# A gated delta-rule layer with an FFN: the gate projected inside the recurrence, and a close by two head pairs at a time

### Which function is being tuned?

```python
def layer(x):                       # x: (8, 2048, 1024) f32, H=16 heads of DH=64
    q, k, v, gate = (heads(x @ W.T) for W in (Wq, Wk, Wv, Wg))
    beta  = sigmoid(x @ Wb.T)
    alpha = exp(-exp(A_log) * softplus(x @ Wa.T + dt_bias))
    q, k = q / norm(q) / sqrt(DH), k / norm(k)
    def step(S, (k_t, q_t, v_t, beta_t, a_t)):
        S = S * a_t
        delta = (v_t - k_t @ S) * beta_t
        S = S + outer(k_t, delta)
        return S, q_t @ S
    ys = scan(step, 0, ...)         # over the 2048 rows
    ctx = rmsnorm(ys, norm_w) * silu(gate)
    return ctx @ Wo.T + bo
x = x + layernorm(layer(layernorm(x)))
# FFN: x and weight rounded to FP6 (E2M3) in blocks of 32 with a scale each
x = x + layernorm(mx_quantize(layernorm(x)) @ mx_quantize(weight).T + bias)
```

### What does the change do?

The gate is no longer projected in the first stage. That stage stores the turned x of each pair in place of the gate; the recurrence loads it again and projects the gate of pair q in slots 0 to 3 of the same pair (`gate`), where the products with the identity are left out. ScalarE applies Silu in slot 4 into a bf16 view of `s_yb`, and four transfers within SBUF place it by windows and head parity (`place_gate`). The norm weight is applied as a per-partition scale when the turned context is evicted. In `close` one transpose turns two head pairs (128x128), so `s_utk` holds two head pairs on its partition halves; the state rows (`sk2`, `sqk`) are stored per window in that order.

```diff
     for i in range(NPAIR):                                  # gpsimd, first stage
...
-            e.wait_ge(*pp_at(i, "g1"))
-            e.tensor_tensor(hd(s_g[:]), hd(s_g[:]), s_nw[:].unsqueeze(1).broadcast_to((128, H, DH)),
-                            ALU.mult).then_inc(*tick("gn", i))
...
             if i < NPAIR:                                   # tensor, first stage
-                for oh in range(2):
-                    project(i, "b", oh)
-                project(i, "g", 0)
+                project(i, "b", 0)
                 if i + 1 < NPAIR:
                     e.wait_ge(*at("xn", i + 1))
                     turn8(s_xn, (i + 1, "x"))
-                project(i, "g", 1)
+                project(i, "b", 1)
...
-            if slot not in (4, 11):                         # spread: useless products
+            if slot > 4 and slot != 11:
                 for n in range(2 - c % 2):
                     e.matmul(P_SU[:], s_idb[:], s_wo[:, n * 512:(n + 1) * 512], start=True, stop=True,
...
         def close(w):
             for rnd, bank in ((0, P_UT), (1, P_SU)):
-                for n in range(4):
-                    mm = e.transpose(bank[0:64, n * 128:(n + 1) * 128],
-                                     s_uh[:, b * 512 + (rnd * 4 + n) * 64:b * 512 + (rnd * 4 + n + 1) * 64],
-                                     s_idf[:])
+                for n in range(2):
+                    o = b * 512 + (rnd * 2 + n) * 128
+                    mm = e.transpose(bank[:, n * 128:(n + 1) * 128], s_uh[:, o:o + 128], s_idf[:])
                 mm.then_inc(*tick("ut%d" % rnd, w))
...
-            for rnd, bank in ((0, P_UT), (1, P_SU)):
-                e.wait_ge(*at("utk%d" % rnd, w))
-                if w + 1 < NW:
-                    for h in range(rnd * 8, rnd * 8 + 8):
...
+            for m in range(4):
+                if m % 2 == 0:
+                    e.wait_ge(*at("utk%d" % (m // 2), w))
+                if w + 1 < NW:
+                    if m == 2:
+                        order = ((2, 0), (3, 0), (0, 1), (1, 1), (2, 1), (3, 1))
+                    else:
+                        order = ((m, 0),) if m < 2 else ()
+                    for n, r in order:
+                        bank, r0 = (P_UT, P_SU)[r], r * 64
+                        for h2 in range(2):
+                            o = n * 128 + h2 * 64
+                            mm = e.matmul(bank[h2 * 64:(h2 + 1) * 64, n * 64:(n + 1) * 64],
+                                          s_lk2[r0:r0 + 64, b * 512 + o:b * 512 + o + 64],
+                                          s_utk[r0:r0 + 64, o:o + 64],
+                                          start=(n == 0), stop=True, skip_group_check=True)
...
+            for r in range(2):                              # the products into P_Y
...
+                if r == 0:
+                    mm.then_inc(*tick("yh", w))
+                    e.wait_ge(*at("yh", w))
...
+        def gate(p, n0, n1):
+            b = p % 2
+            if n0 == 0:
+                e.wait_ge(*at("lt%d" % b, p))
+            for n in range(n0, n1):
+                oh, fb = n // NP, n % NP
+                if fb == 0 and p > 0:
+                    e.wait_ge(*(at("gs", (0, oh)) if p == 1 else at("wor", (0, oh)) if p == 2 else at("ffr", (p - 3, oh))))
+                mm = e.matmul(P_PO[oh][:], s_lt[:, b * D + fb * 128:b * D + (fb + 1) * 128],
+                              s_wg[:, fb * D + oh * 512:fb * D + (oh + 1) * 512], start=(fb == 0), stop=(fb == 7))
+                if fb == 7:
+                    mm.then_inc(*tick("gf", (p, oh)))
+
+        GATE = (((0, 0), (0, 0), (0, 2)), ((2, 3), (3, 6), (6, 8)), ((8, 9), (9, 11), (11, 12)),
+                ((12, 13), (13, 15), (15, 16)))
...
             if q < NPAIR:                                   # post of TensorE
+                if slot < 4:
+                    gate(q, *GATE[slot][part])
...
-                for oh in range(2):                         # scalar, first stage
-                    e.wait_ge(*at("ppf", (i, "g" + str(oh))))
-                    if i > 0 and oh == 0:
-                        e.wait_ge(*at("st_g", j))
-                    e.activation(out=s_g[:, oh * 512:(oh + 1) * 512], in_=pp_bank(i, "g" + str(oh))[:],
-                                 func=AF.Silu).then_inc(*pp_done(i, "g" + str(oh)))
...
+            if q < NPAIR:                                   # post of ScalarE
+                if slot == 3:
+                    e.activation(out=s_sm[:, 216:217], in_=s_eps[:, 0:1], func=AF.Silu)
+                if slot == 4:
+                    if q > 0:
+                        e.wait_ge(*at("ctx", q - 1))
+                    for oh in range(2):
+                        e.wait_ge(*at("gf", (q, oh)))
+                        e.activation(out=s_gs[:, oh * 512:(oh + 1) * 512], in_=P_PO[oh][:], func=AF.Silu
+                                     ).then_inc(*tick("gs", (q, oh)))
+                if slot == 5:
+                    e.activation(out=s_sm[:, 216:217], in_=s_eps[:, 0:1], func=AF.Ln)
...
                 if c == 7:                                  # vector (scalar: utk0, 0:256)
-                    e.tensor_copy(s_utk[r0:r0 + 64, 512:1024], P_SU[0:64, :]).then_inc(*tick("utk1", w))
+                    e.tensor_copy(s_utk[:, 256:512], P_SU[:, 0:256]).then_inc(*tick("utk1", w))
```

More of the change, by code:

```diff
@@ L168, in build_program @@
     s_wf = sbuf("wf_", (128, NP * D), BF16)
+    s_wg = sbuf("wg_", (128, NP * D), BF16)
+    s_nw = sbuf("nw", (128, 1), F32)
     s_b3 = sbuf("b3_", (35, D), BF16)
@@ L173, in build_program @@
     ph0 = []
-    s_w = {m: sbuf("w_" + m, (128, NP * D), BF16, ph0) for m in "kqvbg"}
+    s_w = {m: sbuf("w_" + m, (128, NP * D), BF16, ph0) for m in "kqvb"}
     s_wa = sbuf("wa_", (128, NP * H), BF16, ph0)
@@ L224, in build_program @@
     s_are = sbuf("are", (128, 2 * 4096), F32, ph1)
[L225 to L231, removed]
+    s_lb = sbuf("lb", (128, 2 * 512), BF16, ph1)
     s_lv = sbuf("lv", (128, 2 * D), BF16, ph1)
     s_lkt = sbuf("lkt", (128, 2 * 512), F32, ph1)
+    s_ad = sbuf("ad", (128, 2 * 512), F32, ph1)
     s_lqt = sbuf("lqt", (128, 2 * 512), F32, ph1)
-    s_lb = sbuf("lb", (128, 2 * 512), BF16, ph1)
+    s_s = sbuf("s_", (128, 2 * 512), F32, ph1)
+    s_tx = sbuf("tx_", (128, 2 * 3072), F32, ph1)
     s_bb = sbuf("bb", (128, 256), F32, ph1)
@@ L239, in build_program @@
     s_pd3 = sbuf("pd3", (128, 1792), F32, ph1)
-    s_lk2 = sbuf("lk2", (128, 2 * D), F32, ph1)
-    s_lqk = sbuf("lqk", (128, 2 * D), F32, ph1)
-    s_lg = sbuf("lg", (128, 2 * D), BF16, ph1)
+    s_bd = sbuf("bd", (128, 4 * 2 * NP * 56), F32, ph1)
+    s_u = sbuf("u_", (128, 2 * 64), F32, ph1)
+    s_p1 = sbuf("p1_", (128, 128), F32, ph1)
+    s_utc = sbuf("utc", (128, 2 * 128), F32, ph1)
+    s_p2 = sbuf("p2_", (128, 256), F32, ph1)
+    s_lk2 = sbuf("lk2", (128, 2 * 512), F32, ph1)
+    s_lqk = sbuf("lqk", (128, 2 * 512), F32, ph1)
+    s_lt = sbuf("lt", (128, 2 * D), BF16, ph1)
     s_xr = sbuf("xr", (128, 2 * D), F32, ph1)
     s_uh = sbuf("uh", (128, 2 * 512), F32, ph1)
-    s_utk = sbuf("utk", (128, D), F32, ph1)
+    s_utk = sbuf("utk", (128, 512), F32, ph1)
     s_sgm = sbuf("sgm", (128, 512), F32, ph1)
-    s_p2 = sbuf("p2_", (128, 256), F32, ph1)
+    s_ct = sbuf("ct", (128, D), BF16, ph1)
     s_ya = sbuf("ya", (128, D), F32, ph1)
+    s_lg = sbuf("lg", (128, D), BF16, ph1)
     s_yb = sbuf("yb", (128, D), F32, ph1)
@@ L377, in load_v, with load_state, load_turned, place_gate @@
             e.dma_start(out=s_lv[:, b * D:(b + 1) * D], in_=d_v[p]).then_inc(*tick("lv%d" % b, p, 16))
-        def load_state(p):
-            b = p % 2
[L381 to L387, removed]
+        def load_state(w):
+            b = w % 2
+            for dst, scr, name in ((s_lk2, d_k2, "lk2"), (s_lqk, d_qk, "lqk")):
+                e.dma_start(out=dst[:, b * 512:(b + 1) * 512], in_=scr[w]).then_inc(*tick("%s%d" % (name, b), w, 16))
+        def load_turned(p):
+            b = p % 2
+            e.dma_start(out=s_lt[:, b * D:(b + 1) * D], in_=d_xt[p]).then_inc(*tick("lt%d" % b, p, 16))
+        def place_gate(p):
+            e.wait_ge(*at("gs", (p, 1)))
+            if p >= 1:
+                e.wait_ge(*at("ctx", p - 1))
             for w2 in range(2):
                 for h2 in range(2):
-                    dst = s_lg[h2 * 64:(h2 + 1) * 64, b * D + w2 * 512:b * D + (w2 + 1) * 512]
-                    src = d_g[p, w2 * 64:(w2 + 1) * 64, :].rearrange("t (h g e) -> t g h e", g=2, e=DH)
+                    dst = s_lg[h2 * 64:(h2 + 1) * 64, w2 * 512:(w2 + 1) * 512]
+                    src = s_gs[w2 * 64:(w2 + 1) * 64, :].rearrange("t (h g e) -> t g h e", g=2, e=DH)
                     e.dma_start(out=dst.rearrange("p (h e) -> p h e", e=DH), in_=src[:, h2]
-                                ).then_inc(*tick("lg%d" % b, p, 16))
+                                ).then_inc(*tick("lg", p, 16))
         def load_x(p):
@@ L404, in store, with by_rows @@
```

(103 more changed lines are left out.)

54 lines of the change are left out of this document (27 added, 27 removed), and 6 rows, old and new, of the table SEMS.

### What did one profiled run look like?

One profiled execution on the slowest core, in us unless ns is written; L12 is line 12 of the kernel. 1 busy time (PEld: TensorE's weight loads), 2 busy tenths in 40 slices (PEclk: granted clock), 3 DMA queues, 4 the chain that ended last, 5 costly groups with the idle time before them and its releaser, 6 DMA issues.

```text
span 1564.8 us, 33078 instructions; the slowest of 8 cores (1544.8 to 1564.8 us)
## 1 busy us (share of the span) xinstructions
PE 1169.5 (75%) x10096; PEld 618.4 (40%) x10096; DVE 933.1 (60%) x2404; ACT 838.4 (54%) x2307; POOL 988.8 (63%) x881
## 2 busy tenths in 40 slices
PE   0569888888898627578788787878878878888862
PEld 0234444444444314335344444444434434444420
DVE  1335776776554314446767767767776776776752
ACT  0146556656656413345666665665655666566532
POOL 6103446546232344857888888898898798888522
PEclk9789999999999855575987897797887788789776
DMA  9945445444435497956566856766676576575000
GB/s 154 176 92 183 144 141 177 146 145 159 138 118 178 111 201 158 186 123 144 124 148 141 187 125 160 173 150 152 146 170 140 137 183 152 145 178 118 28 27 27
DMA packets 184692, 222.34 MB, mean 142 GB/s; under 512 B 86819, under 2 KB 107587, under 8 KB 184522
## 3 DMA queue, kind: packets, MB, share of 16 engines
q1 hardware_dynamic: 176570, 207.61, 53.7%
q0 software_dynamic: 7952, 12.62, 5.3%
HBM read 168.49 MB, written 63.96 MB: 149 GB/s over the span
## 4 chain that ended last, share of the span: by engine, by line
PE 45%; DVE 21%; issue 10%; ACT 7%; SPq 6%; POOL 5%; DMA 4%; another core or an unknown queue 1%; DVEq 0%; POOLq 0%; ACTq 0%
PE bank L743 11%; PE bank L1006 7%; PE bank L925 6%; PE bank L948 3%; DMA w_v<-Wv 3%; DVE p_ L1584 3%; DVE p_ L1574 3%; PE bank L978 2%; PE bank L888 2%; PE bank L915 2%; DVE bank L1580 2%; DVE p_ L1578 2%; PE bank L904 2%; DVE cx L1630 2%; SPq L362 2%
## 5 line engine op out<-in xcount | busy, mean ns | idle before, releaser
L925 PE MATMUL bank<-bd,utc 64*64 64x64 f32 (+3 forms) x1280 | 155.6, 324 | 83.7 <-ACT utc L1220 54.6
L1574 DVE TENSOR_TENSOR p_<-tx_,bank 128x128 f32<-128x128 f32 x256 | 72.0, 281 | 237.9 <-PE bank L925 171.8
L1244 ACT ACTIVATE bd<-ad,hm 128x96 f32<-128x96 f32 (+1 forms) x512 | 184.1, 419 | 43.3 <-DMA sqk<-qm_ 31.2
L575 POOL TENSOR_TENSOR kd_<-kh_,gneg_ 128x1024 f32<-128x1024 bf16 x16 | 30.4, 1902 | 245.8 <-PE bank L769 192.3
L925 PEld LDWEIGHTS bank<-bd,utc 128*64 128x64 f32 (+1 forms) x1280 | 85.2, 165 | 188.5 <-issue 186.8
L1220 ACT COPY utc<-bank 64x128 f32<-64x128 f32 x224 | 58.0, 259 | 188.7 <-PE bank L915 188.4
L671 POOL TENSOR_TENSOR pd<-are,tx_ 128x512 f32<-128x512 f32 (+2 forms) x96 | 156.4, 1629 | 0.0
L915 PE MATMUL bank<-idf,u_ 128*64 128x128 f32 x224 | 75.0, 335 | 102.9 <-DVE u_ L1587 91.0
L948 PE MATMUL bank<-wo_,idb 128*128 128x512 bf16 x304 | 124.7, 476 | 0.0
L1230 ACT COPY u_<-bank 128x32 f32<-128x32 f32 x224 | 41.8, 187 | 151.4 <-DVE p_ L1584 146.0
L677 POOL TENSOR_TENSOR tx_<-tx_,pd 128x256 f32<-128x256 f32 x96 | 102.1, 1064 | 13.8
(11 more groups left out here) (195 smaller groups left out, 3081.1 us busy)
## 6 DMA issues: line engine op xcount, KB each, us to landing
are<-sdc SPq DMA_DIRECT2D x64, 1024.0 KB, 14.3
x_<-x SPq DMA_DIRECT2D x16, 512.0 KB, 7.2
sk<-k_ SPq DMA_DIRECT2D x16, 512.0 KB, 7.0
skt<-kt_ SPq DMA_DIRECT2D x16, 512.0 KB, 2.8
sqt<-qt_ SPq DMA_DIRECT2D x16, 512.0 KB, 3.6
sa<-am_ SPq DMA_DIRECT2D x16, 512.0 KB, 4.0
sqk<-qm_ SPq DMA_DIRECT2D x16, 512.0 KB, 5.8
lkt<-skt SPq DMA_DIRECT2D x32, 256.0 KB, 15.1
```

The source lines that it names most:

```text
L925: mm = e.matmul(r[h2 * 64:(h2 + 1) * 64, :, lo * 8:hi * 8], s_utc[0:k1, u0 + h2 * 64:u0 + (h2 + 1) * 64], bd[:, h2, :, (lo - 1) * 8:(hi - ...
L1244: block = e.activation(out=bd[:, :, hp], in_=ad, func=AF.Copy, scale=s_hm[:, hp:hp + 1])
L1574: first = e.tensor_tensor(p1, sq4(t3, 0), row4(r3[:, :, 0:4]), ALU.mult)
```

### How fast was the old version?

| | before |
|---|---|
| time, median of 3 | 1558.65 us |
| span of the profiled execution | 1564.8 us |
| TensorE matmuls busy | 1169.5 us (75%), 10096 |
| VectorE / ScalarE busy | 933.1 (60%) / 838.4 us (54%) |
| GpSimd busy | 988.8 us (63%) |
| DMA moved | 222.34 MB, mean 142 GB/s |
| share of the chain that ended last | PE 45%, DVE 21%, issue 10%, ACT 7% |

### What happened to the run time?

The edit saved 1.5% of the run time.

The kernel after takes 1538.8 us, the median of 4 runs (1527.76 to 1552.64), against 1559.93 us for the kernel before on the same chips. The ratio is 0.985, with a 95% interval of 0.981 to 0.990: 1.5% faster, some 23 us. That is less than the 38 us of the forecast, and inside its range (1493 to 1549). Two of the four runs, the profiled one with 1529.6 us among them, lie near 1529 us; in the other two four cores were granted a lower clock (0.82 to 0.85 against 0.87 and 0.88), and the ratio leaves out only the slowest of them.

A forecast was written before the change was run, and what follows sets the result against it. TensorE was taken to bound the first stage, and the clock to fall in the recurrence: 1558.65 - 59 (first stage) + 21 (recurrence) gave about 1521 us, between 1493 and 1549.

The forecast's parts named there:

- TensorE sets the pace: First stage, sixteen turns that project and store, to about 540 us: TensorE is the limit, busy eight tenths and more.
- 3.0 us off each of sixteen turns, 59 us in all: First stage: sixteen matmuls fewer a turn save 3.0 us net, 48 us; with the gate's weights about 59 us.
- the wait for the gate's weights: First stage: the 10.8 us for loading the gate's weights goes too.
- VectorE and GpSimd have slack: First stage: the work of VectorE and GpSimd there has slack; no size given.
- Gate matmuls cost 1.8 us a pair: Recurrence, chunks 0 to 3: sixteen gate matmuls replace six useless ones; at the lower clock a pair grows roughly 1.8 us.
- ScalarE's evictions and table changes cost 0.5 us a pair: Recurrence: two evictions and two changes of function table on ScalarE add 0.5 us a pair.
- The close saves 0.5 us twice a pair: Window close in the recurrence: half the transposes per bank and half the evicted columns save 0.5 us, twice a pair.
- Storing by head pair moves the same bytes: Stored rows: ordering them by head pair moves the same bytes; no time was added for it.
- The way to slower, ten net matmuls bare at the lower clock,: Recurrence: ten net matmuls at 0.47 us plus 2.5 us of stalled ScalarE, 115 us, about 1599 us; chance of slower 0.11.
- +21 us: Recurrence: net lengthening of 1.3 us a pair, 21 us, from gate matmuls, ScalarE and the close together.

### Why was the prediction right in direction and range, and too high in its gain?

The kernel became 1.5% faster, about 23 us, and not 38. The main cause of the gain is the one named: the first stage no longer projects the gate. With that part alone the kernel took 1518.9 us (ratio 0.975), and its first stage was 39 us shorter. In the whole change the first stage is 34 us shorter, and the recurrence, which took over the gate, is about as long as before: 887.4 us, against 888.7 in the kernel before and 881.9 in the one that only leaves the gate out of the first stage, two executions of the same recurrence. That the sum came out near is in part luck. The first stage gave 25 us less than forecast, the recurrence took 15 to 22 us less than forecast, and the two misses cancel for the most part.

**"TensorE sets the pace" of the first stage; 3.0 us off each of sixteen turns, 59 us in all.** This is the step that failed. It holds for the iterations without weight rounding: iteration 0 lost 14.2 us, where 13.8 were forecast with the wait for the gate's weights, and seven others 3.1 each, 21.5 in all. In the seven in which an FFN weight is rounded a loop sets the pace: GpSimd's passes, VectorE's work behind them, k's normalization, TensorE's projections of q and v, and GpSimd again. They went from 209.0 to 214.1 us together. With GpSimd's two rounding passes taken out of the kernel after, these iterations fell to about 25.5 us each and the whole to 1502.0 us (ratio 0.965). The forecast had said that VectorE and GpSimd have slack; they have idle time, but the loop passes through it. In 150 us of this stage GpSimd stood idle for 70 ahead of its first instruction of an iteration, and yet held TensorE up each time around. Seven iterations that grow by 0.7 in place of losing 3.0 make 26 us, and that is the miss of the stage (59 against 34).

That they grew at all goes with the clock. With the gate taken out, TensorE waits longer in these iterations, and the granted clock of iterations 5 to 10 went from 1.00 to 0.94 in nearly all of them: eight matmuls of q's projection on the chain take 3.44 us and not 1.80. With the gate taken from the first stage alone, the iterations at 0.94 took 30.5 us and the few at 1.00 took 28.8, where the kernel before had 29.5. So at the full clock leaving out the gate would have been worth about 0.7 us in such an iteration; the lower clock took that and about 1 us more. That the clock fell because TensorE had less to do there is argued from what follows on the recurrence; no run put other matmuls in the gate's place in the first stage.

**Gate matmuls cost 1.8 us a pair, since the clock falls in chunks 1 to 3.** The room that TensorE has in these chunks was read from one pair, and the clock was taken as given. That pair was a long one: its chunks 1 to 3 took 10.9 us, where the mean of the steady pairs (3 to 14) is 9.1. What failed is the clock. Against the kernel with the new close alone, chunks 0 to 3 of a steady pair are 0.3 us shorter with the gate's matmuls in them. They keep the granted clock at 1.00, of its two levels (1.2 and 2.4 GHz) the upper, through chunks 2 to 4, where it had been 0.84, 0.58 and 0.52 (means of the steady pairs). With twelve of the sixteen left out it fell to 0.62, 0.52 and 0.50 and a pair took 56.9 us in place of 55.5; with useless products of the same shape in their place both came back. Before a fall TensorE had been working, but less: 1.65 of 3.1 us in the stretch ahead of the one with the fall, in a pair of the kernel with four gate matmuls. The Trainium skill says on this, in "TensorE: Matmul & The Clock Gate", section "What's actually happening": "the default state is throttled, and activity releases the throttle." The traces agree, and the clock of 0.52 in chunk 3 with twelve matmuls less and 1.00 with them is the measured number.

**ScalarE's evictions and table changes cost 0.5 us a pair.** The size of this term is open: chunks 5 to 7 of a steady pair are 0.50 us longer than in the kernel with the close alone. No run took ScalarE's part by itself.

**The close saves 0.5 us twice a pair.** Right: with the close alone a steady pair took 55.2 us, where the two executions of the old recurrence have 56.2 and 56.0. Over the whole recurrence it saved 22.7 us against one of them and 15.9 against the other, where 16 were forecast. On the chain of waits its two transposes took 0.38 us, where 0.29 were forecast, and the eviction 0.37 as forecast.

**Storing by head pair moves the same bytes.** True (222.34 MB before and with the close alone; the whole change, with its turned x and the gate placed by windows, moves 226.5) and beside the point: with the close alone the first stage was 7.7 us longer. The forecast had no term for it.

**Not in the forecast at all: one wait in the first window.** TensorE stood 15.8 us in the first chunk for the turned x of the first pair, which SyncE issued after the small stores of the last blocks. With that one transfer issued earlier the kernel took 1518.1 us, ratio 0.976 where the whole change has 0.985, and the first window 30.5 us in place of 47.1.

**The way to slower, ten net matmuls bare at the lower clock,** did not come about: chunks 0 to 3 of a steady pair take 11.8 us with the gate's matmuls and 12.1 with the close alone. It took more matmuls and the lower clock together, and the matmuls are what ended the lower clock.

In terms of the recurrence: the forecast had +21 us, made of 29 for the gate, 8 for ScalarE and -16 for the close. The traces have -1 or +5, by which of the two executions of the old recurrence one starts from: -23 or -16 for the close, and +21 for the gate with ScalarE's part. Of these 21 us 18 arise in the first window, and the second gives 4 back. Three things stay open: whether filler matmuls in the gate's place would have held the clock up in the rounding iterations, how much ScalarE's evictions and table changes cost, and which part of storing by head pair costs the first stage its 7.7 us.

### What carries over to other kernels?

Before giving a stage's saving to all of its iterations, measure their lengths one by one: a side task that runs in half of them can close a loop that sets the pace there, with every engine partly idle. Where TensorE waits in each step of a serial solve, matmuls moved into its gaps can be free or better, because they can hold the clock up for the chunks behind them, and matmuls taken out of a stage with gaps can let it fall; price them by the clock that they make and not by the one that the trace shows without them. When a new tile is loaded at a change of stage, look where its issue stands in the order of its queue, not only at how long the transfer takes.

### What did the runs show of the hardware that was not expected?

Removing 192 matmuls of 128x512 from the recurrence made it 15.7 us longer (903.1 against 887.4), and putting 192 products without use in their place made it 887.1. The granted clock had only the values 0.5 and 1.0 in the records of every core. A fall in one chunk outlasted it: in the kernel before and in the one with four gate matmuls a pair, the clock fell in chunk 2, stayed near 0.5 through chunk 6 (means of 0.50 to 0.58 in chunks 3 to 6) and came back with the close, which has the most matmuls of all chunks (92 to 98). In the first stage, taking sixteen matmuls out of an iteration went with a fall from 1.00 to 0.94 in the iterations in which TensorE waits for the loop through GpSimd, and those at 0.94 took 1.6 to 1.7 us longer than the few that stayed at 1.00.
